# Half A's queries and keys in pairs of blocks with seven products of 256 token columns, in fp16; one logits step a block later

## The diff under test

The 32 blocks of queries and keys of half A become 16 pairs (`split_block`). Two output blocks, the two halves of the 2048 inputs and the two 256-column halves of A's tokens form a 2 by 2 scheme: seven products of 8 matmuls with 256 columns each, 56 matmuls for a pair, where two blocks had 32 with 512 columns. VectorE makes four weight sums for each pair (`split_sums`) and two additions (`split_adds`), and once four sums of activations (`first_act_sum`); ScalarE makes four copies and two evictions of 256 columns (`split_copies`). A's normalized activations and the weights of its values, queries and keys are fp16, with weight copies of their own in HBM; half B keeps bf16. The new buffers lie where the residual of A (`x1A`) is kept later, so its four loads of 1 MB move from A's key blocks to B's query blocks. The statistics and normalization of B's token blocks are placed up to two blocks later. Step 8 of the attention, the first of half B's tokens, has its logits, shift, and exponential one block later; its other parts stay at the same blocks.

```diff
-BASE = ([AT["q", 1, 0] + 2 + 4 * u for u in range(8)] + [AT_O + o for o in (-2, 4, 10, 20, 27, 33, 41, 49)])
+BASE = ([AT["q", 1, 0] + 2 + 4 * u for u in range(8)] + [AT_O + o for o in (-1, 4, 10, 20, 27, 33, 41, 49)])
-STEP_AT = [(0, 0, 1, 4, 6, 5, 7, 5, 7)] * 8 + [(0, 2, 3, 6, 9, 7, 11, 8, 12), ...
+STEP_AT = [(0, 0, 1, 4, 6, 5, 7, 5, 7)] * 8 + [(0, 1, 2, 5, 8, 6, 10, 7, 11), ...
+FIRST_T_AT = {8 + k: k for k in range(4)}
+XRES_AT = (3, 6, 9, 12)
...
+    def q_out(r, k, col):
+        if r < 8:
+            return qst_a[(2 * r + k) % 4][:, 256 * col:256 * (col + 1)]
+        return kt[0][:, :].rearrange("p (t h) -> p h t", h=H)[:, 2 * (r - 8) + k, 256 * col:256 * (col + 1)]
...
-                if kind == "k" and hf == 0 and i % 4 == 3:
-                    b = i // 4
-                    e.wait_ge(blk_mm, n + 1)
+                if kind == "q" and hf == 1 and i in XRES_AT:
+                    b = XRES_AT.index(i)
+                    e.wait_ge(a_mm, 7 * 16)
+                    e.wait_ge(qk_dv, 32)
+                    e.wait_ge(q_lay, 16)
                     e.dma_start(x1[0][:, 2048 * b:2048 * (b + 1)], x_d[0, b]).then_inc(xr_in[0], 16)
...
+            def split_block(r):
...
+                def group(bank, weights, acts, start):
+                    for c in range(8):
+                        ins = e.matmul(bank[:, 0:256], weights[:, 128 * c:128 * (c + 1)], acts[:, c],
+                                       start=(start and c == 0), stop=(c == 7), skip_group_check=True)
+                    ins.then_inc(a_mm, 1)
...
+                if r < 2:
+                    e.wait_ge(v_ev, 16)
+                    e.wait_ge(l1_ev, 8)
+                else:
+                    e.wait_ge(qk_ev, 2 * (r - 1))
+                    e.wait_ge(qk_dv, 2 * (r - 1))
+                if r == 0:
+                    for bank in (be[0], ga[0]):
+                        e.matmul(bank[:, 0:256], w1[:, 0:128], q_acts("11")[:, 0], start=True, stop=True)
+                group(al[s], w1[:, 0:1024], q_acts("11"), True)
+                e.wait_ge(a_sw, 4 * r + 1)
+                e.wait_ge(a_ts, 2)
+                group(ep[s], q_sums(r, 1), q_acts("T1"), True)
+                e.wait_ge(a_cp, 4 * r + COPY_P1)
+                e.wait_ge(a_sw, 4 * r + 2)
+                e.wait_ge(a_ts, 3)
+                group(be[s], q_sums(r, 2), q_acts("T2"), False)
+                group(al[s], w1[:, 1024:2048], q_acts("21"), False)
+                e.wait_ge(a_cp, 4 * r + COPY_U2)
+                e.wait_ge(a_sw, 4 * r + 3)
+                group(be[s], q_sums(r, 3), q_acts("T3"), False)
+                e.wait_ge(a_sw, 4 * r + 4)
+                group(ga[s], q_sums(r, 4), q_acts("22"), False)
+                e.wait_ge(a_cp, 4 * r + COPY_U3)
+                e.wait_ge(a_ts, 4)
+                group(be[s], w2[:, 1024:2048], q_acts("T4"), False)
...
-                if n >= 3:
+                if n >= 3 and split_of(n - 3) is not None:
+                    e.wait_ge(qk_ev, 32)
+                    e.wait_ge(qk_dv, 32)
+                elif n >= 3:
                     e.wait_ge(*emptied(n - 3))
...
+            def split_copies(r):
+                s = r % 2
+                e.wait_ge(a_mm, 7 * r + P1)
...
+                e.activation(be[s][:, 0:256], al[s][:, 0:256], AF.Copy).then_inc(a_cp, 1)
+                e.wait_ge(a_mm, 7 * r + P5)
...
+                e.activation(q_c5[s][:, :], ep[s][:, 0:256], AF.Copy).then_inc(a_cp, 1)
+                e.wait_ge(a_mm, 7 * r + P6)
+                e.activation(ga[s][:, 0:256], be[s][:, 0:256], AF.Copy).then_inc(a_cp, 1)
+                e.wait_ge(a_mm, 7 * r + P2)
...
+                e.activation(q_out(r, 0, 0), al[s][:, 0:256], AF.Copy).then_inc(qk_ev, 1)
+                e.wait_ge(a_mm, 7 * r + P7)
+                e.activation(q_c3[s][:, :], be[s][:, 0:256], AF.Copy).then_inc(a_cp, 1)
+                e.wait_ge(a_mm, 7 * r + P4)
+                e.activation(q_out(r, 1, 0), be[s][:, 0:256], AF.Copy).then_inc(qk_ev, 1)
...
+            def split_sums(r):
...
+                if r >= 2:
+                    e.wait_ge(a_mm, 7 * (r - 2) + P3)
+                e.tensor_tensor(q_sums(r, 1), a21, a22, ALU.add).then_inc(a_sw, 1)
+                e.wait_ge(a_sw, 4 * r + 1)
+                e.tensor_tensor(q_sums(r, 2), q_sums(r, 1), a11, ALU.subtract).then_inc(a_sw, 1)
+                e.wait_ge(a_sw, 4 * r + 2)
+                e.tensor_tensor(q_sums(r, 3), a11, a21, ALU.subtract).then_inc(a_sw, 1)
+                e.tensor_tensor(q_sums(r, 4), a12, q_sums(r, 2), ALU.subtract).then_inc(a_sw, 1)
+
+            def split_adds(r):
...
+                for k, (bank, copied, product, copy) in enumerate(((ga[s], q_c5[s], P3, COPY_P5),
+                                                                   (ep[s], q_c3[s], P7, COPY_U3))):
+                    e.wait_ge(a_mm, 7 * r + product)
+                    e.wait_ge(a_cp, 4 * r + copy)
+                    e.tensor_tensor(q_out(r, k, 1), bank[:, 0:256], copied[:, :], ALU.add).then_inc(qk_dv, 1)
...
+                r = split_of(n)
+                if r is not None and i % 2 == 0:
+                    if r < 15:
+                        split_sums(r + 1)
+                    split_adds(r)
```

More of the change, by code:

```diff
@@ L64 @@
 PART_NAMES = ("shift", "exp", "weights", "values0", "values1", "meansq0", "meansq1", "apply0", "apply1")
-STEP_AT = [(0, 0, 1, 4, 6, 5, 7, 5, 7)] * 8 + [(0, 2, 3, 6, 9, 7, 11, 8, 12), (0, 2, 3, 6, 9, 7, 11, 8, 12), (0, 2, 3, 6, 7, 7, 11, 9, 13), (0, 2, 4, 8, 10, 9, 11, 10, 14), (0, 1, 3, 5, 9, 7, 11, 8, 12), (0, 2, 3, 6, 9, 8, 11, 8, 12), (0, 2, 3, 6, 10, 7, 11, 6, 11), (0, 3, 3, 6, 8, 7, 11, 8, 12)]
+STEP_AT = [(0, 0, 1, 4, 6, 5, 7, 5, 7)] * 8 + [(0, 1, 2, 5, 8, 6, 10, 7, 11), (0, 2, 3, 6, 9, 7, 11, 8, 12), (0, 2, 3, 6, 7, 7, 11, 9, 13), (0, 2, 4, 8, 10, 9, 11, 10, 14), (0, 1, 3, 5, 9, 7, 11, 8, 12), (0, 2, 3, 6, 9, 8, 11, 8, 12), (0, 2, 3, 6, 10, 7, 11, 6, 11), (0, 3, 3, 6, 8, 7, 11, 8, 12)]
 STEPS_BEFORE_LN2 = (11, 16)
@@ L129, in after_wo, with split_of @@
     return None
+def split_of(n):
+    kind, hf, i = BLOCKS[n]
+    return (n - AT["q", 0, 0]) // 2 if hf == 0 and kind in "qk" else None
 def weight_tiles():
@@ L162, in build_program @@
     wv_d = nc.dram_tensor("wv", [NCH, 128, DIM], BF16, kind="ExternalInput").ap()
+    wq16_d = nc.dram_tensor("wq16", [NCH, 128, DIM], F16, kind="ExternalInput").ap()
+    wk16_d = nc.dram_tensor("wk16", [NCH, 128, DIM], F16, kind="ExternalInput").ap()
+    wv16_d = nc.dram_tensor("wv16", [NCH, 128, DIM], F16, kind="ExternalInput").ap()
     wo_d = nc.dram_tensor("wo", [NCH, 128, DIM], BF16, kind="ExternalInput").ap()
@@ L171, in build_program @@
     vd = nc.dram_tensor("vd", [TPC, DIM], BF16, kind="Internal").ap()
+    w_first = {"q": wq16_d, "k": wk16_d, "v": wv16_d}
     w_dram = {"q": wq_d, "k": wk_d, "v": wv_d, "o": wo_d, "g": wg_d, "u": wu_d, "d": wd_d}
@@ L242, in build_program @@
           for k in range(2)]
+    q_t = [place("q_t%d" % k, 2048, F16, at=at_x + 4096 * k) for k in range(3)]
+    q_t1 = place("q_t1", 2048, F16, at=at_k + 4096)
+    q_sw = [[place("q_sw%d%d" % (k, j), 1024, F16, at=at_x + 12288 + 6144 * k + 2048 * j) for j in range(3)]
+            for k in range(2)]
+    q_c5 = [place("q_c5%d" % k, 256, F32, at=at_x + 24576 + 1024 * k) for k in range(2)]
+    q_c3 = [place("q_c3%d" % k, 256, F32, at=at_x + 26624 + 1024 * k) for k in range(2)]
+    qst_a = [place("qst_a%d" % k, 512, BF16, at=at_x + 28672 + 1024 * k) for k in range(4)]
     amx = place("amx", 32, F32)
@@ L277, in build_program @@
     l1_in = {b: sem("ln1_transposed%d" % b) for b in range(4, 8)}
+    a_mm, a_cp, a_sw, a_ts = (sem("first_pair_products"), sem("first_pair_copies"), sem("first_pair_weight_sums"),
+                              sem("first_act_sums"))
+    qk_dv = sem("first_pair_added")
     v_ev, qk_ev, q_lay = sem("v_evicted"), sem("qk_evicted"), sem("q_laid")
@@ L313, in tile_read, with ran @@
             return v_qt, VB_TILES.index(w) + 1
-        return blk_mm, TILES[w][3] + 1
+        return ran(TILES[w][3])
+    def ran(n):
+        r = split_of(n)
+        if r is not None:
+            return a_mm, 7 * (r + 1)
+        return blk_mm, sum(1 for m in range(n + 1) if split_of(m) is None)
     def w_slot(w):
@@ L324, in act_block @@
     def act_block(b):
-        return act[b // 4][:, :].rearrange("p (c t) -> p c t", c=NCH)[:, :, 128 * (b % 4):128 * (b % 4 + 1)]
+        t = act16[0] if b < 4 else act[1]
+        return t[:, :].rearrange("p (c t) -> p c t", c=NCH)[:, :, 128 * (b % 4):128 * (b % 4 + 1)]
     def x1_chunk(hf, c):
@@ L354, in build_program, with q_weights, q_sums, q_acts @@
     ep = [po[1][:, :], pd[2][:, :]]
+    def q_weights(r, k):
+        return ws16[TILE_OF[AT["q", 0, 0] + 2 * r + k][0] % NSLOT]
+    def q_sums(r, k):
+        if k == 3:
+            return q_weights(r, 1)[:, 0:1024]
+        return q_sw[r % 2][{1: 0, 2: 1, 4: 2}[k]][:, :]
+    def q_acts(which):
```

(122 more changed lines are left out.)

## The program it belongs to

```python
# attention: 16 heads, D = 64; queries, keys of two kinds
q = _split_qk(x @ Wq.T, b, n) * SCALE            # [b, n, 2*H, D]
k = _split_qk(x @ Wk.T, b, n)
v = (x @ Wv.T).reshape(b, n, H, 2 * D).transpose(0, 2, 1, 3)
att = softmax(nan_to_num(einsum('bnqd,bnkd->bnqk', q, k)))   # over heads, token by token
diff = att[:, :, :H, :H] - lam * att[:, :, H:, H:]
out = einsum('bnah,bhnd->bnad', diff, v)
out = out * rsqrt(mean(out * out, -1) + EPS) * (1.0 - LAM_INIT)
return out.reshape(b, n, DIM) @ Wo.T + bo
# ffn, 2048 -> 8192 -> 2048, keeps the 2 largest of every 4 hidden values
h = silu(x @ w_gate) * (x @ w_up)
return _sparsify_2to4(h) @ w_down
# layer
x = x + attn(_layernorm(x)); x = x + ffn(_layernorm(x))
```

## Baseline

| | |
|---|---|
| median of the timed runs | 1722.7 us (1720.99 to 1746.04) |
| the profiled execution's own time | 1720.68 us |
| its span, slowest of 8 cores | 1719.3 us |
| TensorE busy | 1677.9 us (98%) |
| VectorE, ScalarE, GpSimd busy | 1022.3, 489.5, 204.1 us |
| chain that ended last, share of TensorE | 91% |
| 84.00 to 199.20 us (A's queries and keys): TensorE, VectorE, ScalarE, GpSimd busy | 114.62, 19.85, 50.93, 44.53 us |
| DMA share there, and from 199.20 to 322.00 | 0.77 and 0.75 |
| granted clock there, and from 322.00 to 346.50 | 1.00 and 0.93 |
| VectorE's weight sums in the FFN (128x1024 f16, 72 of them), mean | 680 ns |

### Profiler output for the unedited kernel

One profiled execution on the slowest core, in us unless ns is written; L12 is line 12 of the kernel. 1 busy time (PEld: TensorE's weight loads), 2 busy tenths in 40 slices (PEclk: granted clock), 3 DMA queues, 4 the chain that ended last, 5 costly groups with the idle time before them and its releaser, 6 DMA issues.

```text
span 1719.3 us, 26506 instructions; the slowest of 8 cores (1710.2 to 1719.3 us)
## 1 busy us (share of the span) xinstructions
PE 1677.9 (98%) x8781; PEld 770.3 (45%) x8876; DVE 1022.3 (59%) x1568; ACT 489.5 (28%) x712; POOL 204.1 (12%) x269
## 2 busy tenths in 40 slices
PE   6999999899999999999999999999999999999998
PEld 3444444444444444444444444444444444444433
DVE  4040266378775465335367778547777755878764
ACT  3125565524453111000122223122222212232211
POOL 1171334210100101001000000110000111000011
PEclk9999999999999999999999999999999999999999
DMA  8596768576857646446522226982223785222196
GB/s 279 197 265 219 229 192 237 186 230 196 264 169 236 196 151 199 152 151 198 154 99 74 99 75 201 228 232 99 74 99 98 208 241 188 89 83 89 72 260 218
DMA packets 96436, 297.69 MB, mean 173 GB/s; under 512 B 19888, under 2 KB 20144, under 8 KB 94384
## 3 DMA queue, kind: packets, MB, share of 16 engines
q1 hardware_dynamic: 79312, 236.20, 45.7%
q0 software_dynamic: 16992, 59.78, 10.8%
HBM read 247.71 MB, written 37.75 MB: 166 GB/s over the span
## 4 chain that ended last, share of the span: by engine, by line
PE 91%; DVE 4%; DMA 3%; issue 2%; ACT 1%; SPq 0%; DVEq 0%; POOL 0%; ACTq 0%; POOLq 0%
PE pd L638 35%; PE pd L690 17%; PE lg L690 14%; PE po L690 10%; PE pm L690 7%; PE pd L624 5%; DMA ws<-wd 1%; DMA x1A<-xt 1%; PE pd L556 1%; DVE tcb L985 1%; PE lg L586 1%; DMA kd<-kB 1%; PE po L597 0%; PE pd L654 0%; PE pm L605 0%
## 5 line engine op out<-in xcount | busy, mean ns | idle before, releaser
L638 PE MATMUL pd<-act,ws 128*128 128x512 bf16 (+1 forms) x2525 | 558.3, 379 | 4.0 <-issue 1.5
L638 PEld LDWEIGHTS pd<-act,ws 128*128 128x128 bf16 (+1 forms) x2560 | 248.8, 98 | 296.7 <-issue 0.8
L532 POOL DMA_DIRECT2D acc<-stg x64 | 34.6, 540 | 570.6 <-DVE stg L1143 502.6
L624 PE MATMUL pd<-ws,act 128*128 128x512 bf16 x437 | 98.7, 382 | 1.2 <-issue 0.8
L690 PE MATMUL lg<-actt,ws 128*128 128x512 f16 x384 | 90.7, 379 | 0.0
L690 PE MATMUL po<-act,ws 128*128 128x512 f16 x384 | 90.7, 379 | 0.0
L690 PE MATMUL pm<-act,ws 128*128 128x512 f16 x384 | 90.7, 379 | 0.0
L690 PE MATMUL pd<-act,sw 128*128 128x512 f16 x384 | 90.7, 379 | 0.0
L690 PE MATMUL pd<-actt,ws 128*128 128x512 f16 x384 | 90.7, 379 | 0.0
L638 PE MATMUL pd<-hid,ws 128*128 128x512 bf16 x406 | 89.9, 379 | 0.5
L1224 DVE TENSOR_TENSOR hid<-gs,pd 128x512 bf16<-128x512 f32 x32 | 21.9, 686 | 94.1 <-PE pd L638 94.0
(11 more groups left out here) (212 smaller groups left out, 2429.7 us busy)
## 6 DMA issues: line engine op xcount, KB each, us to landing
ws<-wg SPq DMA_DIRECT2D x80, 512.0 KB, 4.4
ws<-wu SPq DMA_DIRECT2D x80, 512.0 KB, 4.3
ws<-wd SPq DMA_DIRECT2D x80, 512.0 KB, 5.9
ws<-wv SPq DMA_DIRECT2D x48, 512.0 KB, 6.1
stg<-acc SPq DMA_DIRECT2D x96, 256.0 KB, 8.4
ws<-wq SPq DMA_DIRECT2D x32, 512.0 KB, 5.8
ws<-wk SPq DMA_DIRECT2D x32, 512.0 KB, 4.9
ws<-wo SPq DMA_DIRECT2D x32, 512.0 KB, 5.7
```

Of the source, the lines that this page charges most:

```text
L532: e.dma_start(dst, stg[STG_SLOT[t]][:, :]).then_inc(st_out[STG_SLOT[t]], 16)
L624: ins = e.matmul(bank[:, :], act[hf][:, tok:tok + 128], w_slot(w)[:, 512 * (c % 4):512 * (c % 4 + 1)], start=(c == 0), stop=(c == NCH - 1))
L638: ins = e.matmul(bank[:, :], lhs[:, 128 * c:128 * (c + 1)], rhs, start=(c == 0), stop=(c == NCH - 1))
```

## Expected

The prediction took TensorE to bound the changed stretch: 18.3 us removed, less what is given back, net 12 us, plus 4 us from the later logits step. From 1722.7 us that gave about 1706 us, range 1699 to 1715.

## Timing with the edit

The kernel needs nearly the same time, 0.20% more.

The change made the kernel a little slower: 1726.4 us against 1723.9 us (medians of 20 runs each); the ratio is 1.0020 with a 95% interval of 1.0013 to 1.0027, or 3.4 us.

The account below looks back on a forecast made before the run.

Parts of the forecast that it names:

- VectorE's sums fit into a pair, even with B's normalization beside them: Query and key pairs: four sums (2.7 us by 680 ns) and two additions fit into 6.05 us beside B's normalization.
- the time of the old blocks: A's queries and keys before the change: three blocks take 10.79 us on TensorE, 3.60 each, so 32 cost 115.1 us.
- Half the time for half the columns: Pairs on TensorE: a product takes 0.865 us, a pair 6.05 us, 16 pairs 96.8 us, which removes 18.3 us.
- the feared 140 ns for a matmul: Pairs, strongest way to a slower kernel: weight loads not hidden behind 256 columns, pairs 125 us, kernel about 1733 us.
- Key evictions cost 0.4 us a pair: Key pairs: ScalarE's evictions, 1.2 us for 256 columns, delay copies TensorE waits for; 0.4 us per pair, 3 for eight.
- the end 2 us: First block after the pairs: it waits for the last eviction and both additions, about 2 us.
- The first pair waits 1 us: Start of the pairs: waiting for the last value evictions and running two extra matmuls costs about 1 us.
- The later logits step wins 4 us: Step 8's logits: one block of 3.6 us now hides most of the 4.8 us key-load wait, winning 4 us.
- No wait from the moved residual loads: B's query blocks: moved loads raise B's DMA share, but with a ring of weights ahead of TensorE no wait is expected.

## Review

### Why the prediction was wrong

The forecast was 1706 us, 1699 to 1715, some 16 us faster. The kernel came out 3.4 us slower. **The main cause is VectorE, which gives the pairs their weight sums while GpSimd lays out the queries beside it and, in some pairs, B's normalization and statistics stand ahead of the sums: GpSimd's copies hold VectorE up, the sums come late, and TensorE waits 7.6 us for them on every core, plus about 1.5 us at half clock behind the longest wait.** The step of the prediction that failed is that VectorE's sums fit into a pair, even with B's normalization beside them; it cost 9 us that the sum had at nothing. A second one, the time of the old blocks, was read 4.6 us too long. With GpSimd's copies written in plain rows alone, VectorE's normalization fell from 3.33 to 1.58 us, the first sum of a pair from 1.37 to 0.89 us, and every wait over 0.3 us for a weight sum vanished; from the first query product to the first logits of the attention six of the eight cores then took 117.6 to 120.7 us, where the changed kernel took 126.3 (median) and the one before 121.0.

Point by point:

- **Three blocks in 10.79 us, 115.1 us for the 32: wrong, they took 110.5 us.** The row read (10.74 us, 49 matmuls) is not three blocks of 16; with one record missing it is 50 matmuls of 216 ns, and a block takes 3.45 us. From the first query block to the first logits, 35 blocks, it was 121.0 us, 35 times 3.456. The FFN's product (eight in 1.73 us, 216 ns each) shown beside it had the same rate and would have caught the slip. It gave 4.6 us to the gain that never were in the kernel.
- **Half the time for half the columns, 6.05 us for a pair: nearly right.** A product of eight took 0.87 us against 1.73, so weight loads do hide behind 256 columns, and the feared 140 ns for a matmul didn't come. A pair without any wait took 6.25 us in the first query pairs, and 6.32 on average in the kernel with the slow writes and the stacking taken out: 101 us for 16, not 96.8. The real prize was thus 9 to 10 us, not 18.3.
- **VectorE's sums (2.7 us by 680 ns each) and additions fit into 6.05 us, even with B's normalization: wrong, and the step that turned the sign.** It took the duration of a sum from the FFN, where GpSimd copies nothing, and added nothing for B's token blocks. In a query pair GpSimd copies for about 4.6 us. A normalization cut to 32 of 2048 columns still took 3.36 us on average; one of 4.46 us began 0.12 us after the first of two of GpSimd's copies and ended with the second: it was waiting, not working. The Trainium skill, "SBUF — State Buffer", section "Who interferes with whom", says that GpSimd and VectorE share a pair of ports under an exclusive lock and that a VectorE instruction with two SBUF inputs contends with a GpSimd instruction that reads SBUF; the sums, which have two such inputs, agree with it (the first sum of a pair took 1.37 us on average and up to 2.2 beside the copies, the third, behind them, 0.69). The same section of the Trainium skill counts `tensor_scalar`, which the normalization is, among the operations that can take both ports for one tensor and then contend; 3.33 against 1.58 us agrees with that. GpSimd paid as well: 2746 ns for a copy, 2354 before. The trace of the kernel before already held the sign: its normalization took 2.94 us beside the same copies, and did no harm, as VectorE was busy for only 20 of 115 us there.
- **The stacking made it worse, and did it only on top of GpSimd's copies.** The change puts one token block's normalization and the next one's statistics (3.2 and 2.4 us) ahead of the same weight sums, twice. With them spread over different pairs the waits fell from 7.6 to 3.2 us and the stretch by 3.7 us. With them stacked and GpSimd's copies plain, no such wait was left, and neither was one over 0.4 us with GpSimd's copies as they are and the normalization and statistics cut to 32 columns (there waits of 4.4 to 7.0 us, for weights or unnamed by the trace, came instead). So the 7.6 us take both: without the stacking 3.2 us are left, without the slow copies none.
- **Key evictions cost 0.4 us a pair, and the end 2 us: nearly right.** A key pair took 6.8 us, 0.5 more than with plain rows (ScalarE's eviction of 256 columns 1302 against 384 ns), 4 us in eight and not 3, and the first block after the pairs waited 2.1 us. Plain key rows alone made the kernel 4.5 us faster, by the ratios.
- **The first pair waits 1 us: right,** 1.0 us on every core and 0.2 us for the two extra matmuls.
- **The later logits step wins 4 us: right, a little more.** The stretch around it fell by 4.7 us, and alone it gave 7.2 us, interval 4.3 to 10. The wait was not hidden in full: with that step alone 1.6 us stayed on core 0, and in the changed kernel 2.1 us on its slowest core, where the load took 9.6 us to land (8.8 before).
- **No wait from the moved residual loads: open.** Waits of 1 to 3.2 us for value weights, ahead of B's last values, appear on four cores of the changed kernel and on none before. But the kernel with the logits step alone has the loads where they were, and on three of its cores step 12's logits come 0.3 to 1.2 us later than the usual 25.2 us after step 11's, by waits for keys or weights. Whether the loads add to it was not tried.

The sum as it was, from the first query product: 5.3 us lost in the first stretch (9 to 10 won; some 9 lost to the late sums, 4 to the key pairs, 2 at the end), 1.2 us lost ahead of it, 4.7 won at the logits step, 0.5 lost between the logits of steps 9 and 15, where waits for value weights stand on four cores, and 0.9 from there to the end, where six cores and not three ran a while at the lower clock near 790 us, in the FFN. That is 3.2 us, and 3.4 was measured.

### What to carry to other kernels

When a change gives an engine new work in a stage, take its durations from that stage, or from one where the same neighbours are at work: here 680 ns in the FFN were 1371 beside GpSimd's copies. Put up each engine's budget pair by pair and not as a sum over the stage, and place rare work (6 us for a token block) where no product waits behind it. Before a long stretch is divided by a count of blocks, check the rate per matmul against another row: a missing record or a run that ends mid-block is worth 4% there.

### What the runs showed of the hardware

- A VectorE operation that is held up shows it in its own duration and not as idle time ahead of it: 32 columns took 3358 ns, 2048 columns without the neighbour 1578, and "idle before" was 0.0 in both. An operation that is too long for its size is a sign of another engine, not of arithmetic.
- Writing 2-byte elements 32 bytes apart costs ScalarE 1302 ns for 256 columns and 384 ns in plain rows; VectorE's addition 1489 and 414 ns; GpSimd's copy of 512 columns 2.4 us and 0.6. The Trainium skill, "SBUF — State Buffer", section "Door 1: The DMA port swizzle", states that SBUF is accessed in lines of 16 bytes and that each access that crosses to a new line pays a penalty; the three pairs of numbers agree in direction.
- With the late sums taken away the next limit stands close behind. In two kernels, the one with the normalization on 32 columns and the one with the plain query layout, the queue that issues weights stood 8 to 18 us at transposes of token blocks, and TensorE waited 4.4 to 7.0 us on every core of the first, and 8.3 us on one core of the second, for weights or for something of that length that the trace doesn't name. With the token blocks spread over the pairs, and both layouts plain, no such wait was left in the stretch (transposes held the queue for 5.6 us at most). In the changed kernel, where VectorE is the slower, none stood in the stretch either.
